# Transformer tile in another order on all engines: scores, then weighted values; fill piece, then transposed q; sum of p, then the parts of q and k

**Trace summary.** How to read it: one execution, slowest core, us unless ns; L and a number is a source line. 1 busy time by engine, 2 the same in 40 slices (tenths; PEclk the granted TensorE clock), 3 DMA queues, 4 the chain that set the end, 5 groups by cost and what they waited for, 6 DMA issues and landing times.

```text
span 2998.0 us, 62576 instructions
## 1 busy us (share of the span) xinstructions
PE 2537.5 (85%) x25648; PEld 1714.4 (57%) x25648; DVE 1879.2 (63%) x2616; ACT 1783.4 (59%) x2161; POOL 1032.6 (34%) x625
## 2 busy tenths in 40 slices
PE   1899979986776997658899898999989989899986
PEld 1788856754555554435555555555555555555553
DVE  5899831125585334357777777677677777777772
ACT  1555533332333112347887888887888778887883
POOL 0000000000000000037566666666656656666650
PEclk8999989987887998769999999999999999999998
DMA  5000020002000000000000000000000000000000
GB/s 179 1 0 0 1 65 1 0 0 66 1 1 0 1 0 0 0 15 2 2 2 31 9 2 2 31 9 2 31 9 2 2 31 8 2 2 2 2 5 11
DMA packets 34028, 39.35 MB, mean 13 GB/s; under 512 B 7932, under 2 KB 28944, under 8 KB 32784
## 3 DMA queue, kind: packets, MB, share of 16 engines
q1 hardware_dynamic: 33088, 36.10, 3.9%
q10 hardware_dynamic: 720, 0.10, 0.0%
HBM read 35.15 MB, written 1.05 MB: 12 GB/s over the span
## 4 chain that ended last, share of the span: by engine, by line
issue 30%; POOL 21%; PE 4%; ACT 1%; DVE 1%; POOLq 0%; ACTq 0%
POOL lt_rotated L1278 14%; POOL lt_scaled L1284 6%; PE lt_psC L1205 1%; POOL lt_xs L1292 1%; PE lt_psC L1177 1%; PE lt_psC L1213 0%; PE lt_psD L1132 0%; POOL lt_p L1300 0%; PE lt_psA L1116 0%; PE lt_psD L1166 0%; ACT lt_oT L1331 0%; PE lt_psD L467 0%; PE lt_psC L481 0%; ACT lt_squares L1318 0%; POOLq L1283 0%
## 5 line engine op out<-in xcount | busy, mean ns | idle before, releaser
L1278 POOL TENSOR_TENSOR lt_rotated<-lt_straight,lt_crossed 128x1024 f32<-128x1024 f32 x192 | 450.1, 2367 | 7.5 <-DVE lt_crossed L1428 7.4
L1284 POOL TENSOR_TENSOR lt_scaled<-lt_rotated,lt_norms 128x1024 f32<-128x1024 f32 x192 | 361.2, 1903 | 261.8 <-ACT lt_norms L1340 261.8
L1300 POOL TENSOR_TENSOR lt_p<-lt_p,lt_rsum 128x1024 f32<-128x1024 f32 x96 | 182.8, 1904 | 361.7 <-DVE lt_rsum L1487 361.7
L1471 DVE TENSOR_REDUCE lt_rmax<-lt_psD 128x16 f32<-128x1024 f32 x96 | 117.6, 1225 | 173.4 <-PE lt_psD L467 173.4
L1434 DVE TENSOR_REDUCE lt_norm_sums<-lt_squares 128x32 f32<-128x2048 f32 x96 | 218.5, 2276 | 0.0
L605 POOL COPY na_kv_u<-ctxT_sb 128x512 f32 (+1 forms) x8 | 4.9, 616 | 602.5 <-SPq L596 557.2
L1205 PE MATMUL lt_psC<-lt_xn,lt_w 128*128 128x512 f32 (+1 forms) x288 | 168.0, 713 | 52.1 <-ACT lt_oT L1331 39.8
L1713 ACT ACTIVATE hT<-psH,w_l_b 128x512 f32<-128x512 f32 x160 | 109.6, 687 | 167.5 <-PE psH L1678 166.7
L1732 DVE SCALAR_TENSOR_TENSOR x_rows<-psY,route_weights,x_rows 128x128 f32 (+1 forms) x256 | 72.1, 344 | 214.4 <-PE psY L1688 213.8
L1116 PE MATMUL lt_psA<-bank,lt_xs 128*128 128x512 f32 x384 | 193.8, 628 | 4.6 <-POOL lt_xs L1292 3.3
L1132 PE MATMUL lt_psD<-bank,lt_xs 128*128 128x512 f32 x384 | 182.4, 598 | 5.2 <-DVE lt_p L1474 5.2
(11 more groups left out here) (287 smaller groups left out, 5880.2 us busy)
## 6 DMA issues: line engine op xcount, KB each, us to landing
bank<-in_L_Wqkv SPq DMA_DIRECT2D x6, 1536.0 KB, 8.3
l_bj<-in_boxes_row SPq DMA_DIRECT2D x1, 4096.0 KB, 12.0
bank<-in_L_Wo SPq DMA_DIRECT2D x6, 512.0 KB, 10.2
bank<-in_L_ffn_w SPq DMA_DIRECT2D x1, 2048.0 KB
lt_w<-in_L_W SPq DMA_DIRECT2D x6, 341.0 KB
w_l_W<-in_L_ffn_W SPq DMA_DIRECT2D x3, 512.0 KB, 6.1
ctxT_sb<-in_ctxT SPq DMA_DIRECT2D x1, 1024.0 KB, 9.0
w_l_w<-in_L_ffn_W SPq DMA_DIRECT2D x2, 512.0 KB
```

The costliest lines, as they stand in the source:

```text
L1278: nc.gpsimd.tensor_tensor(rotated[:, which, :], straight[:, which, :], crossed[:, which, :], ALU.add).then_inc(sig("qk_rotated").sem, 1)
L1284: nc.gpsimd.tensor_tensor(v3(scaled[:, which, :], H), v3(rotated[:, which, :], H), cols(norms[:, which * H:(which + 1) * H]), ALU.mult).th ...
L1300: nc.gpsimd.tensor_tensor(v3(p[:], H), v3(p[:], H), cols(rsum[:]), ALU.mult).then_inc(sig("p_ready").sem, 1)
L1471: nc.vector.tensor_reduce(rmax[:], v3(psD[:], H), AX.X, ALU.max).then_inc(sig("max_ready").sem, 1)
```

**Old kernel.**

| what | before |
|---|---|
| median of 3 runs | 2998.87 us |
| the profiled execution, its own time | 2999.85 us |
| its span in the trace | 2998.0 us |
| TensorE matmuls busy, whole span | 2537.5 us (85%) |
| VectorE, ScalarE, GpSimd busy | 63%, 59%, 34% |
| chain that ended last | issue 30%, POOL 21%, PE 4% |

**Task.**

```python
def attn_layer(x, Wqkv, qs, ksc, Wo):              # 16 heads of 64, window 32
    q, k, v = split_heads(x @ Wqkv)                # INNER = 1024
    q = l2norm(q) * qs;  k = l2norm(k) * ksc
    q = q * cos * scale + rotate_half(q) * sin * scale
    k = k * cos / scale + rotate_half(k) * sin / scale
    sim = where(mask, -max, einsum(q, k) * 8.0)    # local window
    out = softmax(sim) @ v
    return merge_heads(out) @ Wo

def ffn_layer(x, g, bln, W1, b1, W2, b2):
    xn = layer_norm(x) * g + bln
    a, gate = split(xn @ W1 + b1)                  # 341 each: 3 tiles
    return a * gelu(gate) @ W2 + b2

for i in range(6):
    x = attn_layer(shift_tokens(x), Wqkv[i], ...) + x
    x = ffn_layer(shift_tokens(x), ln_g[i], ...) + x
```

**Modification.** In the steps of the transformer stage, on TensorE: the weighted values of unit n - 1 come right behind the scores of unit n; the fill piece comes ahead of the transposes of q; the second hidden tile (r = 3) becomes such a fill piece, other than in the closing steps. On ScalarE: the copy of the weighted values and the exponential come ahead of the squares of q; the copy of transposed q follows the gelu; the two Ln of r = 1 stand together and then the two Exp; the gelu of r = 3 is moved up from the end of the step. On VectorE: the sum of p and its reciprocal come ahead of the rotary parts of q; the gate of the second hidden tile ends step r = 3. The closing steps keep an order of their own.

```diff
@@ -1222,7 +1222,10 @@
                         last = nc.tensor.transpose(psC[:, t * P:(t + 1) * P], end[:, t * P:(t + 1) * P], ident[:])
                     last.then_inc(sig("x_turned").sem, 1)
 
-                def before_p(n, r, g):
+                def is_turned_at(r, g):
+                    return r == 3 and LAST <= g - 2 < GROUPS
+
+                def before_q(n, r, g):
                     if r == 0 and is_group(g - 2):
                         hidden(g - 2, 2, n)
                     if r == 1:
@@ -1232,9 +1235,11 @@
                             outputs(g - 2)
                     if r == 2 and is_group(g - 1):
                         hidden(g - 1, 0, n)
-                    if r == 3 and LAST <= g - 2 < GROUPS:
+                    if is_turned_at(r, g):
                         pe.wait_ge(*sig("oT_ready").got(min(n, UNITS)))
                         turn_end(g - 2)
+                    elif r == 3 and is_group(g - 1):
+                        hidden(g - 1, 1, n)
 
                 def at_end(n, r, g):
                     if r == 0 and is_group(g - 1):
@@ -1243,24 +1248,23 @@
                         variance(g - 1)
                     if r == 2 and is_group(g):
                         project_out(2 * g)
-                    if r == 3 and is_group(g - 1):
-                        if g - 2 >= LAST:
-                            pe.wait_ge(*sig("rows_added").got(g - 1 - LAST))
+                    if is_turned_at(r, g) and is_group(g - 1):
+                        pe.wait_ge(*sig("rows_added").got(g - 1 - LAST))
                         hidden(g - 1, 1, n)
 
                 def step(n, r, g):
                     if is_unit(n):
                         compare(n)
+                    if is_unit(n - 1):
+                        weigh_values(n - 1)
                     if is_unit(n + 2):
                         project_qk(n + 2, 0)
                         project_qk(n + 2, 1)
                     if is_unit(n):
                         project_values(n)
-                    if is_unit(n - 1):
-                        weigh_values(n - 1)
+                    before_q(n, r, g)
                     if is_unit(n + 1):
                         turn(n + 1, 0)
-                    before_p(n, r, g)
                     if is_unit(n):
                         turn_p(n)
                     if is_unit(n + 1):
@@ -1331,11 +1335,13 @@
                     nc.scalar.copy(dst, psC[:].rearrange("p (b h i) -> p b h i", b=SPT, h=HP)).then_inc(
                         sig("oT_ready").sem, 1)
 
-                def norm(n):
+                def log_norms(n):
                     act.wait_ge(*sig("norms_clamped").got(n + 1))
                     act.wait_ge(*sig("qk_scaled").got(2 * n))
                     nc.scalar.activation(norms[:], norm_max[:], ACT.Ln, scale=NORM_UP).then_inc(
                         sig("norms_logged").sem, 1)
+
+                def root_norms(n):
                     act.wait_ge(*sig("norms_logged").got(n + 1))
                     nc.scalar.activation(norms[:], norms[:], ACT.Exp, scale=-0.5).then_inc(sig("norms_ready").sem, 1)
 
@@ -1354,11 +1360,13 @@
                     nc.scalar.activation(xsq[:], psC[:, GRP:2 * GRP], ACT.Square)
                     nc.scalar.copy(xc[:], psC[:, GRP:2 * GRP]).then_inc(sig("xc_ready").sem, 1)
 
-                def deviation(g):
+                def log_variance(g):
                     act.wait_ge(*sig("var_ready").got(g + 1))
                     act.wait_ge(*sig("xc_scaled").got(g))
                     nc.scalar.activation(rstd[:], psC[:, GRP:2 * GRP], ACT.Ln, bias=k.eps[:, 0:1]).then_inc(
                         sig("rstd_logged").sem, 1)
+
+                def root_variance(g):
                     act.wait_ge(*sig("rstd_logged").got(g + 1))
                     nc.scalar.activation(rstd[:], rstd[:], ACT.Exp, scale=-0.5).then_inc(sig("rstd_ready").sem, 1)
 
@@ -1371,12 +1379,14 @@
                                          scale=vecs[l % 2][:, 2 * FT:2 * FT + 1]).then_inc(sig("xn_ready").sem, 1)
 
                 def step(n, r, g):
-                    if is_unit(n + 2):
-                        square(n + 2, 0)
+                    late = r == 3 and LAST <= g - 2 < GROUPS
+                    if is_unit(n - 1):
+                        copy_out(n - 1)
                     if is_unit(n):
                         act.wait_ge(*sig("p_shifted").got(n + 1))
                         nc.scalar.activation(p[:], p[:], ACT.Exp, scale=scale).then_inc(sig("p_exp").sem, 1)
                     if is_unit(n + 2):
+                        square(n + 2, 0)
                         square(n + 2, 1)
                     if r == 2 and is_group(g - 1):
                         shift_and_scale(g - 1)
@@ -1384,16 +1394,16 @@
                         act.wait_ge(*sig("v_proj").got(n + 1))
                         act.wait_ge(*sig("o_ready").got(n - 1))
                         nc.scalar.copy(v[n % 2][:], psD[:]).then_inc(sig("v_ready").sem, 1)
-                    if is_unit(n - 1):
-                        copy_out(n - 1)
-                    if is_unit(n + 1):
-                        copy_turned(n + 1, 0)
                     if r == 0 and is_group(g - 2):
                         gelu(g - 2, 2)
                     if r == 1 and is_group(g - 1):
                         square_x(g - 1)
                     if r == 2 and is_group(g - 1):
                         gelu(g - 1, 0)
+                    if r == 3 and is_group(g - 1) and not late:
+                        gelu(g - 1, 1)
+                    if is_unit(n + 1):
+                        copy_turned(n + 1, 0)
                     if is_unit(n):
                         act.wait_ge(*sig("p_turned").got(n + 1))
                         act.wait_ge(*sig("o_ready").got(n))
@@ -1401,10 +1411,14 @@
                     if is_unit(n + 1):
                         copy_turned(n + 1, 1)
                     if is_unit(n + 2):
-                        norm(n + 2)
+                        log_norms(n + 2)
                     if r == 1 and is_group(g - 1):
-                        deviation(g - 1)
-                    if r == 3 and is_group(g - 1):
+                        log_variance(g - 1)
+                    if is_unit(n + 2):
+                        root_norms(n + 2)
+                    if r == 1 and is_group(g - 1):
+                        root_variance(g - 1)
+                    if late and is_group(g - 1):
                         gelu(g - 1, 1)
 
                 steps(step)
@@ -1475,10 +1489,8 @@
                             sig("p_shifted").sem, 1)
                     if r == 2 and is_group(g - 1):
                         normalise(g - 1)
-                    if r == 0 and is_group(g - 2):
+                    if r == 0 and LAST <= g - 3 and is_group(g - 2):
                         gate(g - 2, 1)
-                    if is_unit(n + 2):
-                        rotary_parts(n + 2, 0)
                     if is_unit(n):
                         dve.wait_ge(*sig("p_exp").got(n + 1))
                         dve.wait_ge(*sig("p_ready").got(n))
@@ -1486,6 +1498,7 @@
                         dve.wait_ge(*sig("sum_ready").got(n + 1))
                         nc.vector.reciprocal(rsum[:], rsum[:]).then_inc(sig("inv_ready").sem, 1)
                     if is_unit(n + 2):
+                        rotary_parts(n + 2, 0)
                         rotary_parts(n + 2, 1)
                         sum_norms(n + 2)
                     if r == 0 and is_group(g - 2):
@@ -1494,6 +1507,8 @@
                         add_ffn(g - 2)
                     if r == 2 and is_group(g - 1):
                         gate(g - 1, 0)
+                    if r == 3 and is_group(g - 1) and not LAST <= g - 2 < GROUPS:
+                        gate(g - 1, 1)
                     if r == 0 and is_group(g - 1):
                         add_attention(2 * (g - 1) + 1)
                     if r == 2 and is_group(g):
```

**Outcome.** Change in run time: -4.4%.

| what | before | after |
|---|---|---|
| median | 3000.15 us (4 runs) | 2867.87 us (4 runs, 2866.82 to 2868.24) |
| ratio, 95% interval | | 0.9559 [0.9544, 0.9574] |
| span of the profiled execution | 2998.0 us | 2866.4 us |
| mean of a step with r = 0, 1, 2, 3 | 17.67, 15.86, 20.59, 14.15 us | 16.06, 15.24, 16.97, 13.85 us |
| their sum, one group of four units | 68.27 us | 62.12 us |

The account below looks back on a forecast made before the run. TensorE was taken as close to the bound: 6.3 us idle plus 1.5 us slow clock a group, less 3.5 us, wins 4.3 us in 24 groups, 103 us. That gives 2896 us; stated 2902 us, range 2865 to 2955 us.

Parts of the forecast that it names:

- TensorE is close to being the bound, and the gain is its idle time: Transformer stage: TensorE is busy 1180 of 1300 us; its idle time, 6.3 us a group of four units, can be won.
- In the r = 2 step the exponential is late behind a second pair of table loads: Shifted p is there at 2035.5, its exponential starts at 2039.1; TensorE stands 2.35 us before transposing q, then runs slow.
- 1.5 us a group are lost to the slow clock: Transformer stage, TensorE: work at the lower clock costs some 1.5 us a group, to be won besides the idle time.
- The opened end at r = 3 and small handshakes: End of the r = 3 step: the copy of transposed k (about 1 us) stands open; 3.5 us left for this and handshakes.
- TensorE's work stays the same: Transformer stage: the change leaves TensorE's work as it was; only idle time and slow-clock time are won.
- The sum: 4.3 us in each of 24 groups, 103 us: Transformer stage: 7.8 us a group to win, less 3.5 us, makes 4.3 us in each of 24 groups, 103 us.
- The other side: Every step: the fill piece delays the transposes of q and p, 0.5 us lost in 96 units, 3047 us; slower 0.04.

**Why the prediction was right in its direction and too small in its size.**

The forecast was 2902 us in a range of 2865 to 2955 us, faster with a chance of 0.93. The kernel took 2867.87 us against 3000.15 us, 132 us less where 97 us were forecast, at the lower edge of the range.

**The main cause.** The change keeps TensorE supplied in the transformer stage: its idle time fell from 6.3 to 2.7 us in each group of four units, and its granted clock, which had fallen in three of four steps with r = 2, stayed at 1.00. Two things do that. First, two Ln and then two Exp in place of Ln, Exp, Ln, Exp at r = 1 take two table loads of 1.28 us out of ScalarE's queue ahead of the exponential of the next step. Put alone into the kernel before, this took it to 2941.4 us, 58 us less, and the mean step with r = 2 from 20.6 to 18.0 us. Second, the rest of the change brings the other 74 us: the order of p first on ScalarE and VectorE and the order of TensorE (weighted values, projections, fill piece, transposes of q), which win only together. With all of the change but the exponential and the sum of p moved back, the kernel took 2943.5 us; with all but TensorE's order, 2985.9 us. Neither beats the pairing alone (2941.4 us). The sum of p ahead of the parts of q makes these late by some 1.3 us a step; the fill piece is what TensorE does meanwhile (with it alone put back behind the transposes of q: 2986.1 us and a mean wait of 1.3 us for the parts of q in each of 65 steps); and the fill piece can stand there without a wait only when the weighted values, which use the same PSUM bank, have been made and copied out early (with them alone put back: 2960.9 us, and TensorE waits 1.1 to 1.3 us a step for their copy).

**Point by point.**

- *TensorE is close to being the bound, and the gain is its idle time.* Right over the stage: it was busy for 91% of it before and 96% after. It is a mean of unlike steps, though: at r = 0 and r = 2 ScalarE was busy for 17.7 of 17.9 and 19.3 of 20.5 us, and what TensorE waited for stood behind ScalarE's queue. Taking two table loads from ScalarE, with no change on TensorE, won 58 us.
- *In the r = 2 step the exponential is late behind a second pair of table loads, and TensorE stands 2.35 us and then runs slow.* Right for most groups. With the loads alone taken away, that wait was 0.47 us and the hidden tile took 1.94 instead of 2.98 us in 15 of 20 groups; in the five where VectorE also multiplies the tables for a layer, the wait stayed at 2.64 us. The prediction took the change as one sum; it did not see that the rest of the change wins only as a whole.
- *1.5 us a group are lost to the slow clock.* Right. In 20 r = 2 steps before, TensorE was busy for 16.2 us at a granted clock of 1.00 (five steps), 17.7 us at 0.92 (ten) and 19.2 us at 0.85 (five), a mean of 17.7 us; after, the mean was 16.2 us, at 1.00. In the length of the steps (19.35, 20.3 to 20.5 and 22.2 us) it was 1.2 us in the mean.
- *The opened end at r = 3 and small handshakes keep 3.5 us a group.* Put too high: 2.7 us of idle time stayed. More than half of it is TensorE's wait of up to 1.3 us for the copy of transposed k at a step's end (30.0 us in 83 steps).
- *TensorE's work stays the same, other than that slow clock.* This is the step that failed; the term was mis-sized. Busy time in a group fell by 2.5 us, from 62.0 to 59.5 us in the mean of 20 groups: 1.5 us at r = 2, by the clock, and 1.0 us in the three other steps (44.3 to 43.3 us), at a clock of 1.00 in both kernels. Ends of matmuls are modelled in the trace, so some of what counts as busy may go with the waits; which part of it that is, was not tried.
- *The sum: 4.3 us in each of 24 groups, 103 us.* In the middle groups it was 6.15 us: 3.6 us idle, where 2.8 us were forecast, and 2.5 us busy, where it was 1.5 us. Over the stage it was 134.5 us.
- *The other side: each step loses 0.5 us, since the fill piece delays the transposes of q and p.* It did not happen: no step grew. The danger was elsewhere. With the two table loads put back into the changed kernel it took 2971.3 us, since the early weighted values then wait 3.47 us for the Ln that reads their bank.

What stays open: the second hidden tile and its gelu, moved up at r = 3 (with one table load fewer in a group), were not tried alone; they were in the changed kernel and in all that was made from it, so the 74 us include what they bring. The steps with r = 3 and r = 0, where they act, took 29.9 us together after the change and 31.8 us before; with the exponential and the sum of p moved back they took 31.7 us, so that the move brought little there without p first.

**What to carry to other kernels.**

When a queue is put in a new order on one engine, ask which value is now late on the next engine and what that engine can do meanwhile: with p first and the r = 3 piece moved, but TensorE's order otherwise left as it was, the kernel was 45 us slower than with the pairing of Ln and Exp alone; with both orders it was 74 us faster. Check every early piece for the buffer that it writes, since its real wait may be for a reader of that buffer (an Ln on another engine here), not for its inputs. Look at busy shares step by step: the engine that is fullest over a stage need not be the one that holds a step up. Table loads in a queue cost whatever stands behind them, which need not be their own length: two of 1.28 us were worth 2.1 us in an r = 2 step at full clock, 3.1 to 5.0 us in one where TensorE had run slow, and 0.2 us where VectorE had more to do. Grouping functions of one table was the cheapest part of the change, 58 us for a few lines.

**What the runs showed of the hardware.**

- A change of function between Ln and Exp cost 1.28 us of table load each time, and the following activation began within 0.02 us of its end. The Trainium skill, "ScalarE: Activation LUTs", section "What ACT_TABLE_LOAD costs", has 1283 ns for the load, which the trace shows too, and about 1380 ns of drain for each switch besides, which these rows do not show: the measurement decides.
- TensorE ran at the higher level of its clock, 2.4 GHz, in all windows of the 20 middle groups after the change. Before, it ran part of the r = 2 steps at 1.2 GHz: the mean granted clock was 0.92 in ten of them, 0.85 in five and 1.00 in five, each time with a wait of 2.34 to 2.50 us ahead of the transposes of q and the same matmuls, so that this wait alone does not tell whether the clock falls. With that wait cut to 0.47 us the clock was 1.00 in all 15 such steps.
- Time that the trace counts as busy on TensorE fell by 1.0 us a group in steps where the clock was full before and after, with the same matmuls.
- VectorE's multiplication of two tiles in SBUF (128 x 512 f32) took 0.69 us when GpSimd was done with its multiplications by the norms and 1.96 us beside them. It ran behind them in the kernel before (0.69 us in each of 19 groups) and beside them in the changed kernel (1.96 us in each of 21) and in that with the pairing alone: there the earlier Exp lets both start together. The product of the tables (128 x 256) took 0.42 us in the kernel before and 2.12 us beside GpSimd with the pairing alone.
